# WKV ratio: reciprocal as exp(-ln) on ScalarE with a Newton step on VectorE

### What does this kernel compute?

```python
def step(carry, kv_t):               # scanned over the sequence
    p, q, o = carry
    no = jnp.maximum(o, u + kt)
    A = jnp.exp(o - no)
    E = jnp.exp(u + kt - no)
    y = (A * p + E * vt) / (A * q + E)
    ...
x = x + jnp.tanh(g_xattn[0]) * wkv(w, u, layernorm(x), ctx)
x = x + jnp.tanh(g_ffn[0]) * moe(layernorm(x), ...)   # softmax(xt @ Wg), shared expert
```

### What was edited?

The denominator of unit n is turned into exp(-ln(den)) by ScalarE, in the buffer EE, and one Newton step is applied on VectorE: with r the approximate reciprocal, y = num * r * (2 - den * r). ScalarE's table set that holds both logarithm and exponential is loaded by name after the gates' tanh, which moves to the front, and the tanh's set is loaded after the last reciprocal.

```diff
--- before.py
+++ after.py
@@ -241,6 +241,7 @@
         o_ok, a2_ok, no_ok, ee_ok = sem("o_ok"), sem("a2_ok"), sem("no_ok"), sem("ee_ok")
         e2_ok, aa_ok, ev_ok, t2_ok = sem("e2_ok"), sem("aa_ok"), sem("ev_ok"), sem("t2_ok")
         den_ok = sem("den_ok")
+        rec_ok = sem("rec_ok")
         q_ok, t1_ok, num_ok = sem("q_ok"), sem("t1_ok"), sem("num_ok")
         a2_exp, e2_exp, aa_exp, ee_exp = sem("a2_exp"), sem("e2_exp"), sem("aa_exp"), sem("ee_exp")
         y_ok, yT_ps, x1_ok = sem("y_ok"), sem("yT_ps"), sem("x1_ok")
@@ -669,16 +670,30 @@
                     act.wait_ge(ready, n + 1)
                     a.activation(cur(buf, n % 2), cur(buf, n % 2), ACT.Exp).then_inc(done, 1)
 
+            def reciprocals(n):
+
+                b = n % 2
+                act.wait_ge(den_ok, n + 1)
+                a.activation(cur(EE, b), cur(O, b), ACT.Ln).then_inc(rec_ok, 1)
+                act.wait_ge(rec_ok, 2 * n + 1)
+                a.activation(cur(EE, b), cur(EE, b), ACT.Exp, scale=-1.0).then_inc(rec_ok, 1)
+
+            act.wait_ge(small_in, 16 * SMALL)
+            a.activation(tg[:, :], gates[:, :], ACT.Tanh).then_inc(tg_ok, 1)
+            a.preload_act_table_set("natural_log_exp_and_others")
             kv(0)
             kv(1)
             exps(0)
             exps(1)
             kv(2)
             kv(3)
-            act.wait_ge(small_in, 16 * SMALL)
-            a.activation(tg[:, :], gates[:, :], ACT.Tanh).then_inc(tg_ok, 1)
+            reciprocals(0)
+            reciprocals(1)
             exps(2)
             exps(3)
+            reciprocals(2)
+            reciprocals(3)
+            a.preload_act_table(ACT.Tanh)
 
             def x1_evac(p):
                 for h in range(KC):
@@ -969,10 +984,11 @@
             def ratio(n):
 
                 b = n % 2
-                dve.wait_ge(den_ok, n + 1)
-                link(v.reciprocal(cur(O, b), cur(O, b)))
+                dve.wait_ge(rec_ok, 2 * n + 2)
                 dve.wait_ge(num_ok, n + 1)
-                v.tensor_tensor(cur(T1, b), cur(T1, b), cur(O, b), ALU.mult).then_inc(y_ok, 1)
+                chain(v.tensor_tensor(cur(T1, b), cur(T1, b), cur(EE, b), ALU.mult))
+                link(v.scalar_tensor_tensor(cur(O, b), cur(O, b), -1.0, cur(EE, b), ALU.mult, ALU.mult))
+                v.scalar_tensor_tensor(cur(T1, b), cur(O, b), 2.0, cur(T1, b), ALU.add, ALU.mult).then_inc(y_ok, 1)
                 dve.wait_ge(y_ok, n + 1)
 
             def residual(p, gate, bank, ready, n, done):
```

### What does the profiler show before the change?

The page is one execution under the profiler, slowest core; times in us unless marked ns, Lnnn a source line. Parts: engine busy times, 40 slices in busy tenths (PEclk is TensorE's granted clock), DMA queues, the critical chain, the costliest instruction groups (busy, mean ns, idle before and its releaser), DMA issues.

```text
span 419.2 us, 7002 instructions
## 1 busy us (share of the span) xinstructions
PE 257.1 (61%) x2388; PEld 197.2 (47%) x2388; DVE 282.7 (67%) x558; ACT 168.1 (40%) x289; POOL 220.2 (53%) x227
## 2 busy tenths in 40 slices
PE   0303012967978888305398858969452299999920
PEld 0303011536458887204378747859442056666510
DVE  3899999964626332696858685784865477777706
ACT  0432221011104335328478953635533056666610
POOL 6598667425127555457656682464545216666630
PEclk9955555789899999755979995966855589999985
DMA  7999995001040230083000040010012242321127
GB/s 206 287 366 379 328 380 204 0 14 38 0 145 4 89 112 23 18 278 124 0 2 2 2 154 0 2 40 14 2 53 76 76 103 73 90 84 51 41 70 241
DMA packets 36465, 43.73 MB, mean 104 GB/s; under 512 B 7307, under 2 KB 28278, under 8 KB 36432
## 3 DMA queue, kind: packets, MB, share of 16 engines
q1 hardware_dynamic: 30736, 37.15, 27.6%
q0 software_dynamic: 2640, 6.12, 4.0%
q10 hardware_dynamic: 3056, 0.02, 0.4%
HBM read 25.44 MB, written 18.94 MB: 106 GB/s over the span
## 4 chain that ended last, share of the span: by engine, by line
PE 41%; DVE 26%; POOL 9%; issue 8%; DMA 7%; ACT 6%; SPq 1%; DVEq 0%; POOLq 0%; ACTq 0%
PE ps L1312 35%; DVE xn L920 5%; DVE arena L973 3%; DVE arena L1130 2%; ACT arena L793 2%; POOL thb L534 2%; POOL made L539 2%; DVE arena L944 2%; DMA wts<-in_L_ffn_down_proj 2%; POOL arena L568 2%; POOL rs L431 1%; DVE arena L941 1%; PE ps L1666 1%; DVE arena L958 1%; PE ps L1435 1%
## 5 line engine op out<-in xcount | busy, mean ns | idle before, releaser
L1312 PE MATMUL ps<-wts,arena 128*128 (+3 forms) x356 | 74.0, 335 | 0.0
L568 POOL TENSOR_TENSOR arena<-arena 128x1024 f16<-128x1024 f32 x16 | 34.0, 2128 | 38.5 <-ACT arena L793 38.5
L793 ACT ACTIVATE arena<-ps 128x1024 f32<-128x1024 f32 (+1 forms) x48 | 46.2, 1023 | 18.8 <-PE ps L1312 15.9
L1312 PEld LDWEIGHTS ps<-wts,arena 128*128 128x128 f16 (+1 forms) x356 | 39.4, 113 | 16.9 <-issue 1.3
L1130 DVE TENSOR_REDUCE arena<-ps 128x4 f32<-128x1024 f32 (+1 forms) x24 | 29.0, 1220 | 14.1 <-PE ps L1312 13.7
L659 ACT ACTIVATE arena<-ps 128x256 f16<-128x256 f32 (+2 forms) x54 | 26.5, 499 | 23.5 <-PE ps L1639 18.5
L1312 PE MATMUL ps<-arena,hT 128*128 128x128 bf16 (+1 forms) x128 | 33.1, 279 | 2.5 <-ACT arena L793 1.6
L618 POOL DMA_INDIRECT made<-arena x23 | 22.8, 991 | 22.1 <-ACT arena L873 21.6
L1312 PE MATMUL ps<-arena,wts 128*128 128x128 f32 (+2 forms) x224 | 28.6, 275 | 1.8 <-DVE x_sb L984 1.1
L920 DVE TENSOR_SCALAR xn<-x_sb,mv,rs 128x256 f32<-128x256 f32 x32 | 24.2, 807 | 6.5 <-POOL rs L431 6.3
L1312 PE MATMUL ps<-xT,sw_sb 128*128 128x512 f32 x48 | 28.1, 740 | 0.8 <-ACT xT L659 0.7
(11 more groups left out here) (221 smaller groups left out, 747.6 us busy)
## 6 DMA issues: line engine op xcount, KB each, us to landing
disp<-zrow SPq DMA_DIRECT2D x9, 1040.0 KB, 14.2
wts<-in_L_ffn_W SPq DMA_DIRECT2D x16, 352.0 KB, 8.0
wts<-in_L_ffn_gate_up_proj SPq DMA_DIRECT2D x8, 512.0 KB, 5.1
arena<-disp SPq DMA_DIRECT2D x23, 130.0 KB, 2.1
wts<-in_L_ffn_W SPq DMA_DIRECT2D x8, 256.0 KB, 7.9
wts<-in_L_ffn_down_proj SPq DMA_DIRECT2D x8, 256.0 KB, 5.4
arena<-made SPq DMA_DIRECT2D x8, 256.0 KB, 4.9
xn<-disp SPq DMA_DIRECT2D x4, 260.0 KB, 3.6
```

What stands on the lines that cost most here:

```text
L568: g.tensor_tensor(pT[:, 1, u % 2, s, :], p32[:, n % 2, :], pT[:, 0, u % 2, s, :], ALU.subtract).then_inc(lo_pool, 1)
L793: a.activation(dst.rearrange("p (h a c) -> p a h c", a=2, h=nh // 2), src, ACT.Exp).then_inc(done, 1)
L1312: return t_.matmul(o, lhsT=l, rhs=r, start=start, stop=stop)
```

### How fast was the old version?

| what | value |
|---|---|
| median of 3 runs | 418.65 us (417.68 to 419.17) |
| the profiled execution: own time, span | 419.17 us, 419.2 us |
| busy, share of the span | PE 61%, DVE 67%, ACT 40%, POOL 53% |
| the chain that ended last | PE 41%, DVE 26%, POOL 9%, issue 8%, DMA 7%, ACT 6% |
| share of the reciprocals (L973) on that chain | 3.2% |
| gates tanh (L679) on ScalarE | 0.20 us at 36.24 us |
| router weights rw_sb, two loads | issued at 3.8 and 4.5 us, landed 9.0 to 10.1 us later |

### What was predicted before the run?

The change was taken to act in the first 84 us, on VectorE's chain of waits with in-order ScalarE tied to it: 4 us later at the routing, less 0.3 for clock, about 3.7 us, hence 422.4 us; range 418.8 to 426.0 us.

### Faster or slower?

The edit cost 2.1% of the run time.

The changed kernel took 426.97 us (median of 4 runs, 425.77 to 428.06) against 418.91 us before: a ratio of 1.021, interval 1.0172 to 1.0248. A later set of 4 runs (median 424.10 us) beside fresh runs of the kernel before gave 1.0117 (1.0037 to 1.0197). It is slower; by how much, and whether by 2%, is less certain than the direction, and the last experiment shows why. Ratios, intervals and medians over several sets leave out executions in a slower state, so that they differ a little from what the medians of the single sets give.

The account below looks back on a forecast made before the run.

Parts of the forecast that it names:

- The start: ScalarE's first evacuation: waiting for all small loads and loading a further table delays it 0.4 or 1.7 us, counted +1.
- The first two ratios: VectorE beside GpSimd: three two-input operations replace reciprocal and multiply, 1.9 us less without contention, 0.9 us gained each, -1.8.
- The gain upstream: Ahead of the evacuation of xT: start and first two ratios together give -0.8 us, said to be already in 79.5.
- The order on ScalarE: Evacuation of xT behind reciprocals(3) and tanh load: starts near 79.5 us, shared matmuls 8 us later, VectorE's routing 4 us later.
- A higher clock for the matmuls behind: TensorE's matmuls that follow run back to back and might win some time back by a higher clock: 0.3 us.
- All that is left arrives at the end: Downstream of the routing the chain follows this path through TensorE, so about 3.7 us reach the kernel's end.

Follow-up runs that it names:

- the last experiment: The changed kernel run once more without edits, beside fresh runs of the kernel before: 424.10 us (4 runs), 4.4 us above those fresh runs (419.67 us).

### Why the change was slower, and why the prediction's size was not right

The change made the kernel slower: 426.97 us against 418.91 us, and 424.10 us in a second set of runs. The main cause is the order of ScalarE's list. The last reciprocals and the load of the tanh's table were put ahead of the evacuation of xT, which moved from 71.42 us to 81.39 us and held up TensorE. With only these two evacuations moved ahead of the last reciprocals the kernel took 418.64 us, and the second half's matmuls started 6.7 us earlier. The second cause is the start: the gates' tanh, now in front, waited for the router's weights and was followed by another table load. With only that wait narrowed the kernel took 420.82 us, and with both edits 414.37 us, against 419.79 us in fresh runs of the kernel before.

The forecast was 422.4 us with a range of 418.8 to 426.0 us; the measured median lies 0.97 us above that range. Two things put it there: the sum was 1.9 us short of the 5.6 us that the traces show, and the first set lies another 2.5 us higher than these 5.6 us explain. The second is in part chance: 5.6 us on 418.91 us would be 424.5 us, and the second set's median, 424.10 us, lies inside the range too. Point by point:

- **The start, counted as +1 us: too small.** It was bounded by 0.4 and 1.7 us, on the assumption that the router's weights land near 14.5 us, which is near the latest time in the trace of the kernel before (issued at 4.5 us, landed at most 10.1 us later). The tanh's own table load was free (done at 7.2 us), but the wait ended at 16.15 us: the second of the two loads of the weights was issued at 4.8 us and took 11.3 us, where the longest before had taken 10.1 us. With 0.20 us of tanh and 1.28 us of table load the first evacuation came 1.92 us late. Why the weights land later is open; in the four other traces with the same wait the tanh started at 16.05 to 16.35 us. The Trainium skill's page "ScalarE: Activation LUTs", section "What ACT_TABLE_LOAD costs", gives about 1283 ns for the load, and this trace agrees with 1.28 us. That page of the Trainium skill adds a drain of about 1380 ns to each switch; here the load before xT starts 0.02 us after the Exp and the evacuation 0.02 us after the load, so no such drain shows.
- **The first two ratios, counted as -0.9 us each: the step that failed.** The prediction saw that VectorE's two-input operations slow down beside GpSimd and then counted half of the gain. None of it came: two of the three operations met GpSimd and took 1.66 to 1.75 us instead of 0.69 us, so the two ratios took 4.18 us and 4.01 us against 4.10 us with reciprocal and multiply. With VectorE's reciprocal put back and ScalarE left as changed, the evacuation of xT came at 81.40 us, not 81.39 us. The Trainium skill's page "SBUF — State Buffer", section "SBUF: two separate sides", has the rule: VectorE with two SBUF inputs and a GpSimd operation that reads SBUF take turns on a shared pair of ports, and the loser waits for the whole instruction. The trace agrees: VectorE's second operation, begun at 45.27 us, ended at 47.02 us, 0.55 us after GpSimd's addition (44.76 to 46.47 us), and the reciprocal, which has one input, took 3.34 us beside GpSimd and 3.35 us alone.
- **The gain upstream, said to be in the evacuation's 79.5 us: it was not in it.** The last denominator of the kernel before (76.82 us), Ln and Exp (1.26 us) and the load (1.28 us) make 79.4 us without any shift; with the forecast 0.8 us of gain it would have been 78.6 us. So the forecast in fact counted nothing upstream, where +1.9 us came. Had it counted the gain, it would have been 0.8 us further off: this slip was luck.
- **The order on ScalarE, counted as the evacuation near 79.5 us and +4 us at the logits: right in kind.** The evacuation started at 81.39 us, 1.9 us later than said, all of it the late start. From there on the steps took 1.1 us to the matmuls, 5.9 us of matmuls, 0.7 us of tanh and 1.3 us of gating, against 1.4, 6.3, 0.6 and 1.4 us counted, and the logits came at 90.46 us, 5.3 us later than before and not 4 us.
- **A higher clock for the matmuls behind, counted as -0.3 us: too small, but given back.** One group of eight shared matmuls behind the logits took 3.68 us where it had taken 5.37 us: the granted clock in it was 1.00 and not 0.68. TensorE had begun that part 6.2 us late, so VectorE's residual behind it was 4.5 us late. GpSimd, still busy with the dispatch, then took up the next statistics 1.1 us late. Together the loss grew from 5.3 us at the logits to 5.6 us, +0.3 us and not -0.3 us.
- **All that is left arrives at the end, 3.7 us: right in kind, 5.6 us in size.** At the start of the 58 matmuls of the second half the changed kernel is 5.6 us behind, and the rest of this pair's spans is the same to 0.3 us. Of the missing 1.9 us, 1.3 us were there at the logits (+1.9 us of late evacuation, less 0.6 us of shorter steps) and 0.6 us came behind them.
- **The remainder, from 5.6 us to the 8.06 us between the medians, is not the change's by anything that the traces show.** The prediction had no term for it. The attention stage, which the change leaves alone, took 84.58 us in the kernel before and 84.56 us in the changed one, both at a mean granted clock of 0.71, but 78.98 us at 0.78 in another execution of the changed kernel. Its second set of four runs came out 4.4 us above the kernel before, and over all executions the two are 6.9 us apart. Four runs on each side do not average this out. What decides the clock in one execution was not tested and stays open.

### What carries over to other kernels?

Before work is moved to an engine that runs in order, look at what stands behind it in that engine's list: the price is the wait for the moved work's input, here some 8 us for evacuations of 0.6 us each, of which 5.4 us were the wait for the last denominator and only 1.3 us the work itself, with another 1.3 us for the table load. While GpSimd works beside it, one slow single-input operation of VectorE and a multiply (4.10 us) can be as good as three fast two-input operations (4.18 us); price VectorE operations by rows in which GpSimd runs beside them. When an instruction is moved to the front, narrow its wait to the data that it reads.

### What did the runs show of the hardware that was not expected?

- Beside GpSimd's tensor-tensor work, VectorE's two-input operations on 128x512 fp32 went from 0.69 us to between 1.66 and 1.75 us and a scan from 1.23 us to 2.17 us, while a reciprocal stayed at 3.34 us. With the reciprocal replaced, GpSimd's own addition went from 1.25 us to 1.71 us.
- The granted clock of one stretch with the same work differed between executions of one program, 0.71 and 0.78, and with it the stretch, by 5.6 us. That is as much as the whole early effect of this change, while the stages ahead of it repeated to 0.15 us.
